# One core, gated attention and routed experts: VectorE's softmax sums, head evictions and low half of q shared with GpSimd and ScalarE, both norms moved to VectorE

### Which function is being tuned?

```python
# x, ctx: (64, 128, 256); weights (256, 256); windowed attention, 16 heads of 16, window 16
def xattn(query, kv):
    Q, K, V = heads(query @ Wq.T + bq), heads(kv @ Wk.T + bk), heads(kv @ Wv.T + bv)
    Kw, Vw = the 16 keys and values up to each position (zeros ahead of the first)
    scores = einsum('bhsd,bhswd->bhsw', Q, Kw) / sqrt(16), masked to positions of the row
    out = einsum('bhsw,bhswd->bhsd', softmax(scores), Vw)
    return out @ Wo.T + bo
x = x + tanh(g_xattn) * xattn(layernorm(x), ctx)
# 8 experts, top 2 by logits = layernorm(x) @ w_g.T, capacity 2560, 256 -> 1024 -> 256
x = x + tanh(g_ffn) * moe(layernorm(x))     # h = square(relu(buf @ c_fc)); h @ c_proj
```

### Which lines change?

VectorE no longer sums the 48 weights of each head: GpSimd folds them to 24 and 12, and VectorE sums the 12. The heads are taken out of PSUM unscaled, rows 0 to 63 by VectorE and 64 to 127 by ScalarE, and GpSimd scales them in SBUF. ScalarE keeps q in full and GpSimd makes its low half. The two norms go from ScalarE to VectorE as (x - mean) * rstd, so GpSimd no longer makes mean * rstd and its negative. TensorE's `turn_p` waits for both copies of the heads and `turn_o` for the scaling.

```diff
...
@@ -347,12 +347,40 @@
             def low_part(k, r, part):
                 g = (r // 4) % 2
-                pool.wait_ge(full_done, gcnt(k, r, 2) - (1 if part == 0 else 0))
+                pool.wait_ge(full_done, gcnt(k, r, 3) - 2 + (0, 1, None, 2)[part])
                 if part == 0:
                     pool.tensor_tensor(xT_hl[:, 1], full[:, :, :], xT_hl[:, 0], ALU.subtract).then_inc(xT_lo, 1)
+                if part == 1:
+                    pool.tensor_tensor(q_hl[:, 1], full[:, :, :], q_hl[:, 0], ALU.subtract).then_inc(q_lo, 1)
                 if part == 3:
                     pool.tensor_tensor(vw[:, g, 1, 1], full[:, :, :].rearrange("p a (b d) -> p (a b) d", d=D), vw[:, g, 1, 0],
                                        ALU.subtract).then_inc(v_lo, 1)
+            def fold_weights(k, r):
+                pool.wait_ge(e_done, cnt(k, r))
+                at = SLOT - KW
+                pool.tensor_tensor(half_w[:, :, :], es[:, r % 2, :, at:at + KW // 2], es[:, r % 2, :, at + KW // 2:SLOT], ALU.add).then_inc(half_sum, 1)
+                pool.wait_ge(half_sum, cnt(k, r))
+                if not isint(k) or r >= 1:
+                    pool.wait_ge(sum_done, cnt(k, r - 1))
+                pool.tensor_tensor(quarter_w[:, :, :], half_w[:, :, 0:KW // 4], half_w[:, :, KW // 4:KW // 2], ALU.add).then_inc(quarter_sum, 1)
+            def scale_o(k, r):
+                pool.wait_ge(rinv_done, cnt(k, r))
+                pool.wait_ge(o_low, cnt(k, r))
+                pool.wait_ge(o_high, cnt(k, r))
+                pool.tensor_tensor(osb[:, :, :], osb[:, :, :], rinv[:, :, :, :].rearrange("p j x h -> p (j x h)").unsqueeze(2).to_broadcast([P, 16, HD]),
+                                   ALU.mult).then_inc(o_done, 1)
+            def low_piece(k, r):
+                b = r % 2
+                pool.wait_ge(wp_hi, cnt(k, r))
+                if not isint(k) or r >= 2:
+                    pool.wait_ge(wp_out[b], 16 * (4 * k + r // 2))
+                pool.tensor_tensor(wp_s[:, b, 1], wp_raw[:, b], wp_s[:, b, 0], ALU.subtract).then_inc(wp_done, 1)
             def rstd_in(k, r):
                 pool.wait_ge(dve_ln, gcnt(k, r, 2))
@@ -361,23 +389,20 @@
                 if not isint(k) or r >= 4:
                     pool.wait_ge(xn_done, gcnt(k, r - 4))
                 pool.tensor_tensor(rstd[:, :], var_e[:, :], mhalf[:, 0:GB], ALU.pow).then_inc(rstd_done, 1)
-                pool.wait_ge(rstd_done, gcnt(k, r))
-                pool.tensor_tensor(mr[:, :], mv[:, :, 0], rstd[:, :], ALU.mult).then_inc(mr_done, 1)
-                pool.wait_ge(mr_done, gcnt(k, r))
-                pool.tensor_tensor(shift[:, :], zrow[:, 0:GB], mr[:, :], ALU.subtract).then_inc(shift_done, 1)
-
-            def low_piece(k, r):
-
-                b = r % 2
-                pool.wait_ge(wp_hi, cnt(k, r))
-                if not isint(k) or r >= 2:
-                    pool.wait_ge(wp_out[b], 16 * (4 * k + r // 2))
-                pool.tensor_tensor(wp_s[:, b, 1], wp_raw[:, b], wp_s[:, b, 0], ALU.subtract).then_inc(wp_done, 1)
+            def rstd_2(k, r):
+                pool.wait_ge(st2_done, cnt(k, r, 2))
+                pool.tensor_tensor(var_e2[:, :], mv2[:, 1:2], eps_t[:, 0:1], ALU.add).then_inc(var2_done, 1)
+                pool.wait_ge(var2_done, cnt(k, r))
+                if not isint(k) or r >= 1:
+                    pool.wait_ge(xn2_done, cnt(k, r - 1))
+                pool.tensor_tensor(rstd2[:, :], var_e2[:, :], mhalf[:, 0:1], ALU.pow).then_inc(rstd2_done, 1)
             rstd_in(0, 0)
             low_part(0, 0, 0)
             rstd_in(0, 4)
             split_c(0, 0)
+            low_part(0, 0, 1)
             low_part(0, 0, 3)
             pool.wait_ge(init_act, 2)
             pool.tensor_scalar(gx_s[:, :], gtanh[:, 0:1], 1.0 / WA, None, ALU.mult)
@@ -387,17 +412,10 @@
             add_xb(0, 0)
             def step(k, r):
+                if valid(k, r, 0):
+                    fold_weights(k, r)
                 if valid(k, r, 2):
-                    pool.wait_ge(st2_done, cnt(k, r - 2, 2))
-                    pool.tensor_tensor(var_e2[:, :], mv2[:, 1:2], eps_t[:, 0:1], ALU.add).then_inc(var2_done, 1)
-                    pool.wait_ge(var2_done, cnt(k, r - 2))
-                    if valid(k, r, 3):
-                        pool.wait_ge(xn2_done, cnt(k, r - 3))
-                    pool.tensor_tensor(rstd2[:, :], var_e2[:, :], mhalf[:, 0:1], ALU.pow).then_inc(rstd2_done, 1)
-                    pool.wait_ge(rstd2_done, cnt(k, r - 2))
-                    pool.tensor_tensor(mr2[:, :], mv2[:, 0:1], rstd2[:, :], ALU.mult).then_inc(mr2_done, 1)
-                    pool.wait_ge(mr2_done, cnt(k, r - 2))
-                    pool.tensor_tensor(shift2[:, :], zrow[:, 0:1], mr2[:, :], ALU.subtract).then_inc(shift2_done, 1)
+                    rstd_2(k, r - 2)
                 if has_next(k, r):
                     if r % 4 == 0:
                         split_c(k, r + 4)
@@ -406,11 +424,12 @@
                         if not isint(k) or r >= 4:
                             pool.wait_ge(x1_done, cnt(k, r - 3))
                         add_xb(k, r + 4)
-                if r % 4 in (0, 3) and has_next(k, r):
+                if r % 4 != 2 and has_next(k, r):
                     low_part(k, r + 4, r % 4)
                 if r % 4 == 1 and ahead(k, r):
                     rstd_in(k, r + 7)
                 if valid(k, r, 0):
+                    scale_o(k, r)
                     low_piece(k, r)
             schedule(pool, step)
@@ -428,10 +447,15 @@
             def keep_full(k, r, part):
                 if part > 0:
-                    act.wait_ge(xT_lo, gcnt(k, r))
+                    act.wait_ge(xT_lo if part == 1 else q_lo, gcnt(k, r))
                 elif not isint(k) or r >= 4:
                     act.wait_ge(v_lo, gcnt(k, r - 4))
-                act.activation(full[:, :, :], ps_g[:, :, :], ACT.Copy).then_inc(full_done, 1)
+                if part != 1:
+                    i = act.activation(full[:, :, :], ps_g[:, :, :], ACT.Copy)
+                else:
+                    for c in range(DC):
+                        i = act.activation(full[:, c], ps_g[:, c], ACT.Identity, bias=bq_s[:, c:c + 1])
+                i.then_inc(full_done, 1)
             def prep(k, r, part):
                 g = (r // 4) % 2
@@ -448,6 +472,7 @@
                     for c in range(DC):
                         i = act.activation(q_hl[:, 0, c], ps_g[:, c], ACT.Identity, bias=bq_s[:, c:c + 1])
                     i.then_inc(q_hi, 1)
+                    keep_full(k, r, 1)
                 if part == 2:
                     act.wait_ge(k_ps, gcnt(k, r))
                     act.activation(kT[:, g, 0, :, :, KPAD:KS], ps_g[:, :, :].rearrange("p c (b s) -> p c b s", b=GB), ACT.Copy).then_inc(k_hi, 1)
@@ -456,28 +481,21 @@
                     act.activation(vw[:, g, 1, 0], ps_g[:, :, :].rearrange("p a (b d) -> p (a b) d", d=D), ACT.Copy).then_inc(v_hi, 1)
                     keep_full(k, r, 3)
-            def norm_out(k, r):
-
-                g = (r // 4) % 2
-                act.wait_ge(shift_done, gcnt(k, r))
-                if not isint(k) or r >= 4:
-                    act.wait_ge(xT_ps, gcnt(k, r - 4))
-                for b in range(GB):
-                    i = act.activation(xn[:, b], xg[:, g, b], ACT.Identity, bias=shift[:, b:b + 1], scale=rstd[:, b:b + 1])
-                i.then_inc(xn_done, 1)
-
             def weights(k, r):
                 act.wait_ge(s_sub, cnt(k, r))
                 win = es[:, r % 2, :, SLOT - KW:SLOT]
                 act.activation(win, win, ACT.Exp, scale=HD ** -0.5 / (WA * WA)).then_inc(e_done, 1)
-            def norm2(k, r):
-                b = r % 2
-                act.wait_ge(shift2_done, cnt(k, r))
-                if not isint(k) or r >= 2:
-                    act.wait_ge(xn2_out[b], 16 * (4 * k + r // 2))
-                    act.wait_ge(x2T_ps, cnt(k, r - 2))
-                act.activation(xn2[:, b], x1[:, b], ACT.Identity, bias=shift2[:, 0:1], scale=rstd2[:, 0:1]).then_inc(xn2_done, 1)
+            def take_o(k, r):
+                act.wait_ge(o_ps, cnt(k, r))
+                if not isint(k) or r >= 1:
+                    act.wait_ge(oT_ps, cnt(k, r - 1))
+                o = ps_p[:, :, :].rearrange("p a (n d) -> p (a n) d", d=64)
+                for v in (2, 3):
+                    rows = slice(32 * v, 32 * v + 32)
+                    i = act.activation(osb[rows], o[rows, :, v * HD:(v + 1) * HD], ACT.Copy)
+                i.then_inc(o_high, 1)
             def high_piece(k, r):
@@ -489,7 +507,6 @@
                 act.wait_ge(wp_step, cnt(k, r))
                 act.activation(wp_s[:, b, 0], wp_raw[:, b], ACT.Copy).then_inc(wp_hi, 1)
-            norm_out(0, 0)
             act.wait_ge(weights_in, 16 * 3)
             act.activation(w_hl[:, :, 0], w_raw[:, :], ACT.Copy, scale=WA).then_inc(init_act, 1)
             prep(0, 0, 0)
@@ -499,7 +516,6 @@
```

(92 more changed lines are left out.)

### Where does the old version spend its time?

How to read it: one execution, slowest core, us unless ns; L and a number is a source line. 1 busy time by engine, 2 the same in 40 slices (tenths; PEclk the granted TensorE clock), 3 DMA queues, 4 the chain that set the end, 5 groups by cost and what they waited for, 6 DMA issues and landing times. The chain is left out here.

```text
span 1597.3 us, 49206 instructions
## 1 busy us (share of the span) xinstructions
PE 1403.9 (88%) x16250; PEld 1185.2 (74%) x16251; DVE 1095.7 (69%) x2254; ACT 926.4 (58%) x1686; POOL 761.7 (48%) x878
## 2 busy tenths in 40 slices
PE   3888888888888788669799999999999999999996
PEld 1566666666666566559688898888888889888885
DVE  4788888888888888769555555555555555555553
ACT  2566666667676767427455555555555555555553
POOL 2444444444454545227545454544545445454454
PEclk9899999999999999859899999999999999999998
DMA  3344344443444434500383332323233232232322
GB/s 130 100 118 120 114 119 117 118 117 117 117 121 118 117 117 122 150 10 0 134 280 60 48 49 43 51 46 48 46 46 50 46 49 47 45 49 46 49 46 40
DMA packets 94581, 134.16 MB, mean 84 GB/s; under 512 B 11056, under 2 KB 72656, under 8 KB 93456
## 3 DMA queue, kind: packets, MB, share of 16 engines
q1 hardware_dynamic: 67024, 94.86, 19.9%
q0 software_dynamic: 27456, 37.77, 14.7%
HBM read 73.61 MB, written 52.69 MB: 79 GB/s over the span
## 5 line engine op out<-in xcount | busy, mean ns | idle before, releaser
L1299 PE MATMUL pe_h<-xe_T,we_sb 128*128 128x256 f16 x3408 | 420.2, 273 | 12.4 <-issue 10.1
L1313 PE MATMUL pe_y<-we_sb,h_hl 128*128 x3408 | 418.2, 273 | 1.4 <-DVE h_hl L1367 1.4
L1364 DVE TENSOR_TENSOR sq_sb<-r_sb 128x512 f32<-128x512 f32 x284 | 195.9, 690 | 317.9 <-ACT r_sb L1259 310.2
L1299 PEld LDWEIGHTS pe_h<-xe_T,we_sb 128*128 x3408 | 332.5, 98 | 57.2 <-issue 18.0
L1313 PEld LDWEIGHTS pe_y<-we_sb,h_hl 128*128 128x128 f16 x3408 | 332.7, 98 | 40.2 <-issue 1.7
L1207 POOL DMA_INDIRECT rows_in<-xn_rows,idx_st x146 | 147.9, 1013 | 369.7 <-PE pe_x L1280 315.2
L1217 POOL DMA_INDIRECT out_rows<-y_sb,idx_st x142 | 246.2, 1734 | 46.8 <-issue 43.1
L1259 ACT ACTIVATE r_sb<-pe_h 128x512 f32<-128x512 f32 x284 | 167.6, 590 | 162.4 <-PE pe_h L1299 161.3
L1367 DVE TENSOR_TENSOR h_hl<-sq_sb,h_hl 128x512 f16<-128x512 f32 x284 | 196.6, 692 | 23.0 <-ACT h_hl L1263 3.6
L1263 ACT ACTIVATE h_hl<-r_sb 128x512 f16<-128x512 f32 x284 | 179.0, 630 | 21.2 <-ACT r_sb L1259 3.4
L1249 ACT ACTIVATE y_sb<-pe_y,p_st 128x256 f32<-128x256 f32 x142 | 67.2, 473 | 176.3 <-PE pe_y L1313 165.8
(11 more groups left out here) (151 smaller groups left out, 2250.5 us busy)
## 6 DMA issues: line engine op xcount, KB each, us to landing
wp_raw<-in_w SPq DMA_DIRECT2D x64, 256.0 KB, 4.2
w_split<-wp_s SPq DMA_DIRECT2D x64, 256.0 KB, 3.1
we_sb<-w_split SPq DMA_DIRECT2D x8, 2048.0 KB, 8.3
xg<-in_x SPq DMA_DIRECT2D x18, 512.0 KB, 5.9
cg<-in_ctxT SPq DMA_DIRECT2D x18, 512.0 KB, 6.7
out_rows<-x SPq DMA_DIRECT2D x64, 128.0 KB, 2.5
xn_rows<-xn SPq DMA_DIRECT2D x64, 128.0 KB, 1.7
vw<-vw SPq DMA_DIRECT2D x32, 192.0 KB, 2.7
```

Of the source, the lines that this page charges most:

```text
L1299: i = pe.matmul(ps_h[:, c % 2, half * MT:(half + 1) * MT], weights(v, w, ci * F + f * P, P), xT[:, b, a, ci], start=(ci == 0 and w == 0 an ...
L1313: i = pe.matmul(ps_y[:, b, s, 0:D], h_hl[:, c % HR, a, half * MT + s * P:half * MT + (s + 1) * P], weights(v, w, at, D), start=(c == 0 and ...
L1364: dve.tensor_tensor(sq_sb[:, c % 2], r_sb[:, c % 2], r_sb[:, c % 2], ALU.mult).then_inc(sq_done, 1)
```

### How long did it take before?

| | |
|---|---|
| median time | 1598.27 us (1597.54 to 1601.68, 3 runs) |
| profiled execution | 1599.14 us, span 1597.3 us, mean granted clock 0.962 |
| busy share of the span | PE 88%, DVE 69%, ACT 58%, POOL 48% |
| 100 to 560 us (47 batches): busy of 460 us | PE 379.6, DVE 402.3, ACT 316.1, POOL 222.3 |
| same stretch: GpSimd's root for the second norm (L392, L396) | 190 and 541 ns |
| same stretch: ScalarE's copy of 64x256 of PSUM (L512) | 373 ns |
| same stretch: ScalarE's norms (L466, L480) | 594 and 600 ns for 128x256 |
| same stretch: VectorE's low half of q (L748), ScalarE's high half (L449) | 747 and 670 ns, two per group of four batches |

### Faster or slower?

The kernel now needs 11.8% more time.

The changed kernel took 1786.24 us (1785.18 to 1793.39, 4 runs) against 1599.18 us (1597.54 to 1601.68): ratio 1.1178, interval 1.1145 to 1.1211, 187 us slower. A run over 1.5% above the fastest of its kernel counts as slow and is left out of all medians and ratios, which was so for one run in all, of 1740.5 us, in the experiment that moves the softmax and the scaling.

The account below looks back on a forecast made before the run. VectorE was taken to bound attention at 8.6 us busy per batch, in a loop with TensorE; the new loop's terms summed to 11.6 us against 9.8, +109 us over 60 batches. Forecast 1700 us, range 1630 to 1745.

Parts of the forecast that it names:

- What bounded the kernel before, and what VectorE would gain: Attention: VectorE bounds a batch at 8.6 us busy, in a loop with TensorE, and falls to about 7.2 us.
- The round: Attention: a longer loop across GpSimd, VectorE and ScalarE makes a batch take 11.6 us against 9.8, +109 us over 60 batches.
- The second norm on VectorE: In the attention loop, after GpSimd's root and before the short sum and softmax: 0.3 us per batch.
- The two folds: GpSimd folds the next batch's weights, 384 and 192 columns, before the root: about 1.35 us, from 1.16 us for 512.
- the other terms: Rest of the attention loop, including scaling 0.6 us, piece 1.16, root 0.75, softmax 1.86, exponential 0.84, evictions 1.95, handovers 0.4.
- TensorE idles more: Attention: with batches at 11.6 us against 9.8, TensorE stands idle more; no separate size given.
- The strongest way to the other side: Attention: GpSimd keeps ahead, VectorE gets back 0.9 us over 64 batches, about 1540 us; chance of faster 0.12.

### Why was the prediction right in its direction and wrong in its size?

**Main cause.** The change relieved VectorE by putting GpSimd's results in front of what VectorE does next. In VectorE's own order the softmax of the next batch stood behind a norm and a short sum that need GpSimd's root and folds. GpSimd made those only after it had scaled the heads and split a piece of weights. The scores were ready at 413.7 us and the maximum over them began at 416.9 us. So all engines turned with one round through GpSimd, VectorE and ScalarE, 12.85 us per batch against 9.8 us; over the 60 batches that the prediction counted this is 183 us, and 187 were lost. Moving the softmax alone ahead of that norm and sum, with no operation removed, took the kernel from 1786.2 to 1709.1 us: 77 us are shown to be this wait. With the norm alone moved behind the softmax it took 1746.7 us. The other 110 us are not shown to be this wait.

**What bounded the kernel before, and what VectorE would gain.** The prediction put VectorE at 8.6 us per batch and saw it fall to 7.2. It fell only to 8.5 (307.7 us in 36 batches): the two norms were put at 0.6 us and took 1.35 and 0.6 us. That VectorE had less to do didn't help, as it was idle a third of the stretch and no engine was full. When VectorE got its full sum over 48 weights back, and the folds on GpSimd went, the kernel was 50 us faster (1736.6 us).

**The round.** The prediction added up a loop: GpSimd scales the heads, splits the piece, folds and makes the root; VectorE does the norm, the short sum and the softmax; ScalarE the exponential, the evictions and its half of the heads, for which TensorE's next transposes wait. Its members and their order were right. The sum was 11.6 us and the measured round 12.85. The step that failed is the size of two terms:

- The second norm on VectorE was put at 0.3 us, as if GpSimd's operations beside it cost it nothing. It measured 1.35 us on average, 0.41 us in two of four batches and 2.01 and 2.42 us in the other two, where GpSimd was in a long operation. This is the term that failed most, 1.05 us per batch.
- The two folds were put at 1.35 us, in proportion to their columns. They measured 1.03 + 0.60 = 1.63 us: in a round at 408 to 422 us 384 columns took 0.99 us and 192 took 0.59 us, more than half, so a part of about 0.2 us (an estimate from these two) doesn't shrink with the columns.

Together they are 1.33 us; the other terms came out a little smaller. The gap of 1.25 us per batch over 60 batches is 75 of the 86 us between 1700 and 1786; another 7 are that the sum itself gave 1707 and the forecast was 1700. Where GpSimd was made to wait until the second norm was done, before its split of the context and its sum of x and bias, that norm took 0.41 us in all batches and the kernel 1762.0 us. So the holding of the second norm by these two operations is shown to be worth 24 us, and not the 54 us that the same arithmetic gave for this edit. The first norm took longer instead (967 ns for one, against 646); that the missing 30 us went there isn't shown.

**TensorE idles more.** Right: in 100 to 560 us it was busy 341.3 us, against 379.6 before. What went with it was put at nothing: the granted clock in this stretch fell from 0.97 to 0.81, and a batch's work on TensorE took 9.5 us instead of 8.1. In the round at 408 to 422 us the scores were still ready 3.2 us before VectorE asked for them, so it cost nothing there; what it cost elsewhere isn't shown.

**The strongest way to the other side** (GpSimd stays ahead, so that its results are ready when VectorE asks) didn't happen: VectorE stood 69 us in 36 batches waiting for the root.

**A rival that the trace suggests.** TensorE's largest wait was for ScalarE's copy of the heads, 62 us in 100 to 560 us. Taking that copy ahead of ScalarE's evictions made the kernel 1887.0 us, 101 us slower. The wait was where the round ended, not what made it long.

**What stays open.** Not all comes back by order. With the second norm, the short sum and the reciprocal behind the softmax and behind VectorE's copy of the heads, and with the scaling ahead of GpSimd's low half of the projection, the kernel took 1700.0 us; with both norms back on ScalarE as well, 1691.8 us, a difference that is not clear of the noise. The expectation had been 1610 and 1625 us. The scaling's place mattered, 1771.5 against 1700.0 us, but only in that order of VectorE; where the norm still stood ahead of the heads, moving it gained nothing (1719.8 against 1709.1 us). Some 93 us therefore remain with the folds, the scaling, q's low half on GpSimd and the split copies in place. No run here parts them: the longer way of each batch through the engines, operations that hold one another (with the norms on ScalarE, VectorE's masked copies of q took 1339 ns instead of 864) and TensorE's lower clock (0.87 in that kernel, some 9 us of TensorE's time for a batch against 8.1) are all seen in the trace, and their shares weren't measured. To undo the scaling and the split of the copies, or q's low half, alone wasn't tried, nor to take the folds out (50 us in the changed order) together with the reordering.

### What carries over to other kernels?

Before work is taken off a busy engine, write down the round that the new handovers close, in each engine's own order, and add it up: here 12.85 us of round stood against 8.5 us of work on the engine that was relieved. A result from a slow helper has to be asked for behind everything that can go on without it. And a wait that is the longest in a list is not yet the cause: moving its end made this kernel slower.

### What did the runs show of the hardware?

- VectorE's 128x256 float32 norm with scalars from SBUF took 0.40 to 0.41 us by itself and 2.01 to 2.43 us beside a 2.12 to 2.35 us operation of GpSimd, and then ended within 0.2 us of that operation's end. The engine's record shows this as its own duration and not as a wait.
- It goes both ways: GpSimd's split of a piece took 1.16 us, and 1.6 us where VectorE's masked copies of q and a norm ran beside it (1.25 us on average in the changed kernel).
- TensorE's eight transposes of the weights took 1.07 us at the upper level of its clock (2.4 GHz, granted 1.00, at 434.66 us, behind a wait of 2.06 us) and 1.94 us at the lower (1.2 GHz, granted 0.50, at 409.14 and 422.61 us, behind waits of 2.45 and 3.03 us); the mean granted clock over 100 to 560 us was 0.97 before, 0.81 in the changed kernel and 0.74 in the slowest experiment.
